# Sums of self attention on four column groups, values' product in blocks of 32 rows, half of the inverse copied by VectorE, maxima signalled tile by tile

### What does this kernel compute?

```python
q = jnp.einsum('bse,hed->bhsd', x, Wq) + bq[None, :, None, :]
k = jnp.einsum('bse,hed->bhsd', x, Wk) + bk[None, :, None, :]
v = jnp.einsum('bse,hed->bhsd', x, Wv) + bv[None, :, None, :]
scores = jnp.einsum('bhsd,bhtd->bhst', q, k) / jnp.sqrt(jnp.float32(DH))
scores = jnp.where(causal[None, None, :, :], scores, -jnp.inf)
attn = jax.nn.softmax(scores, axis=-1)
out = jnp.einsum('bhst,bhtd->bhsd', attn, v)
out = out.transpose(0, 2, 1, 3).reshape(x.shape[0], seq_len, NUM_HEADS * DH)
return out @ Wo + bo
```

### Which lines change?

The sums go to four blocks of 32 partitions: head h's queries 0 to 255 in block h, queries 256 to 511 in block 2+h, so that `su` is 256 columns wide and not 512. The values' product is written in the same blocks of 32 rows (head h, features 0 to 31 in block h, features 32 to 63 in block 2+h); `Wo` and `bv` are reordered on the host to match. Ln, Exp and the Newton step's first product work on 256 columns; its second step is done as two operations of 64 partitions x 256 columns, each writing its own half of `r_neg`, and two copies on VectorE fill the other halves. The first product is written to a new tile `r_err` and no longer over `su`. The maxima's semaphore is raised once for each query tile and the rows' DMAs wait for their own tile, in four pairs with four pairs of semaphores; `scores` waits in its second group for the row of tile 1 alone and in its third for that of tile 0.

```diff
+Q = D // 2
+QUARTER = [slice(Q * g, Q * (g + 1)) for g in range(4)]
...
-        ln_sum = sb("ln_sum", [128, S])
-        r_near = sb("r_near", [128, S])
+        ln_sum = sb("ln_sum", [128, S // 2])
+        r_near = sb("r_near", [128, S // 2])
+        r_err = sb("r_err", [128, S // 2])
...
-        su = banks[:, 7, :]
+        su = banks[:, 7, 0:S // 2]
...
+        NEEDS = ((3, 2), (1,), (0,))
...
             def scores(v, g):
...
-                    if (j, at) == GROUPS[g][0] and g < 2:
-                        for f in ((0, 1), (2,))[g]:
-                            pe.wait_ge(rows_in[f][v % 2], rows_of(v, f))
+                    if (j, at) == GROUPS[g][0]:
+                        for i in NEEDS[g]:
+                            pe.wait_ge(rows_in[i][v % 2], rows_of(v))
...
             def sums(v):
...
                 for h in (0, 1):
-                    mm(su[HALF[h], 0:T], ones64[:, :], p_of(v, 0, h, 0, T), start=True, stop=True)
+                    mm(su[QUARTER[h], 0:T], ones64[:, 0:Q], p_of(v, 0, h, 0, T), start=True, stop=True)
                 for h in (0, 1):
-                    last = mm(su[HALF[h], T:S], ones64[:, :], p_sum[:, v % 2, h, :], start=True, stop=True)
+                    mm(su[QUARTER[2 + h], :], ones64[:, 0:Q], p_sum[:, v % 2, h, T:3 * T], start=True, stop=True)
+                for h in (0, 1):
+                    last = mm(su[QUARTER[h], T:2 * T], ones64[:, 0:Q], p_sum[:, v % 2, h, 0:T], start=True, stop=True)
...
             def weigh(v):
...
-                    for h in (0, 1):
-                        last = mm(o_ps[HALF[h], j * T:S], v_nat[:, v // 2 % 2, j, v % 2, HALF[h]], p_of(v, j, h, 0, S - j * T),
-                                  start=(j == 0), stop=(j == NT - 1))
+                    for part in (0, 1):
+                        for h in (0, 1):
+                            last = mm(o_ps[QUARTER[2 * part + h], j * T:S],
+                                      v_nat[:, v // 2 % 2, j, v % 2, h * D + part * Q:h * D + (part + 1) * Q],
+                                      p_of(v, j, h, 0, S - j * T), start=(j == 0), stop=(j == NT - 1))
...
             def maxima(v, k):
...
-                last.then_inc(max_out, 1)
+                    last.then_inc(max_out, 1)
...
             def inverse(v):
...
-                V.tensor_tensor(su, su, r_near[:, :], ALU.mult).then_inc(err_out, 1)
+                V.tensor_tensor(r_err[:, :], su, r_near[:, :], ALU.mult).then_inc(err_out, 1)
...
-                V.scalar_tensor_tensor(out=r_neg[:, :], in0=su, scalar=2.0, in1=r_near[:, :],
-                                       op0=ALU.subtract, op1=ALU.mult).then_inc(neg_out, 1)
+                own = [r_neg[HALF[n], n * S // 2:(n + 1) * S // 2] for n in (0, 1)]
+                for n in (0, 1):
+                    V.scalar_tensor_tensor(out=own[n], in0=r_err[HALF[n], :], scalar=2.0, in1=r_near[HALF[n], :],
+                                           op0=ALU.subtract, op1=ALU.mult).then_inc(neg_out, 1)
+                for n in (0, 1):
+                    dve.wait_ge(neg_out, 2 * v + n + 1)
+                    V.tensor_copy(r_neg[HALF[1 - n], n * S // 2:(n + 1) * S // 2], own[n]).then_inc(spread_out, 1)
...
             def rows(v):
...
-                for k, fill in enumerate(FILLS):
-                    sp.wait_ge(max_out, 3 * v + k + 1)
-                    for i, _ in fill:
-                        for h in (0, 1):
-                            sp.dma_start(shift[h * D:h * D + 1, v % 2, i * T:(i + 1) * T].bitcast(f32),
-                                         neg_max[:, v % 2, h, i:i + 1].bitcast(f32)).then_inc(rows_in[k][v % 2], 16)
+                for i in (3, 2, 1, 0):
+                    sp.wait_ge(max_out, max_of(v, i))
+                    for h in (0, 1):
+                        sp.dma_start(shift[h * D:h * D + 1, v % 2, i * T:(i + 1) * T].bitcast(f32),
+                                     neg_max[:, v % 2, h, i:i + 1].bitcast(f32)).then_inc(rows_in[i][v % 2], 16)
```

More of the change, by code:

```diff
@@ L79, in self_attention @@
         q_done, k_done, v_done = sem("q_done"), sem("k_done"), sem("v_done")
-        rows_in = [[sem(f"rows_in{k}_{n}") for n in (0, 1)] for k in range(3)]
+        rows_in = [[sem(f"rows_in{i}_{n}") for n in (0, 1)] for i in range(NT)]
         max_done, st_done, o_done, sum_done = sem("max_done"), sem("st_done"), sem("o_done"), sem("sum_done")
@@ L83, in self_attention @@
         ln_out, near_out = sem("ln_out"), sem("near_out")
-        ql_out, kl_out, max_out, err_out, neg_out, o_out = (
-            sem("ql_out"), sem("kl_out"), sem("max_out"), sem("err_out"), sem("neg_out"), sem("o_out"))
+        ql_out, kl_out, max_out, err_out, neg_out, spread_out, o_out = (
+            sem("ql_out"), sem("kl_out"), sem("max_out"), sem("err_out"), sem("neg_out"), sem("spread_out"), sem("o_out"))
         x_nat_in, bias_done, keys_done, keys_hi_out, keys_out, bias_out, x_out, y_done, prep = (
@@ L104, in place, with rows_of, max_of @@
             return v // PAIRS, v % PAIRS
-        def rows_of(v, k):
-            return 32 * len(FILLS[k]) * (v // 2 + 1)
+        NEEDS = ((3, 2), (1,), (0,))
+        def rows_of(v):
+            return 32 * (v // 2 + 1)
+        def max_of(v, i):
+            return NT * v + NT - i
         def p_of(v, j, h, lo, hi):
@@ L125, in maxima @@
                 if v or k:
-                    pe.wait_ge(max_out, 3 * v + k)
+                    pe.wait_ge(max_out, NT * v + k)
                 for i, at in FILLS[k]:
@@ L324, in reciprocal @@
                 if v:
-                    act.wait_ge(neg_out, v)
+                    act.wait_ge(neg_out, 2 * v)
                 nc.scalar.activation(r_near[:, :], ln_sum[:, :], ACT.Exp, scale=-1.0).then_inc(near_out, 1)
@@ L345, in maxima @@
             def maxima(v, k):
-                if v >= 2:
-                    dve.wait_ge(rows_in[k][v % 2], rows_of(v - 2, k))
                 dve.wait_ge(max_done, 3 * v + k + 1)
                 for i, at in FILLS[k]:
+                    if v >= 2:
+                        dve.wait_ge(rows_in[i][v % 2], rows_of(v - 2))
                     n = (i + 1) * T
@@ L391, in inverse @@
                     dve.wait_ge(o_out, v)
-                V.scalar_tensor_tensor(out=r_neg[:, :], in0=su, scalar=2.0, in1=r_near[:, :],
-                                       op0=ALU.subtract, op1=ALU.mult).then_inc(neg_out, 1)
+                own = [r_neg[HALF[n], n * S // 2:(n + 1) * S // 2] for n in (0, 1)]
[5 more added lines that the diff above has]
+                    V.tensor_copy(r_neg[HALF[1 - n], n * S // 2:(n + 1) * S // 2], own[n]).then_inc(spread_out, 1)
             def normalise(v):
                 b, p = place(v)
-                dve.wait_ge(neg_out, v + 1)
+                dve.wait_ge(spread_out, 2 * v + 2)
                 dve.wait_ge(o_done, v + 1)
@@ L609, in rest_of_layer @@
         cols = lambda h: slice(TILES[h][0] * T, (TILES[h][-1] + 1) * T)
-        FREE = {"n0": (bias_out, 1), "n1": (keys_out, 1), "x0": (max_out, 3 * UNITS), "x1": (exp_out, 3 * UNITS),
+        FREE = {"n0": (bias_out, 1), "n1": (keys_out, 1), "x0": (max_out, NT * UNITS), "x1": (exp_out, 3 * UNITS),
                 "x2": (o_out, UNITS)}
@@ L911, in clear_values @@
             def clear_values():
-                pool.wait_ge(max_out, 3 * UNITS)
+                pool.wait_ge(max_out, NT * UNITS)
                 P.memset(vx[:, :, :, :, :], 0.0).then_inc(zeroed, 1)
@@ L1098 @@
     pairs = lambda w: w.transpose(1, 0, 2).reshape(E, PAIRS, 2 * D).transpose(1, 0, 2)
+    quarters = lambda w: w.reshape(PAIRS, 2, 2, Q, -1).transpose(0, 2, 1, 3, 4).reshape(PAIRS, 2 * D, -1)
     x = g["x"]
@@ L1106 @@
         "b_qk": np.stack([g["L0_attn_b" + n].reshape(PAIRS, 2 * D).T for n in "qk"], 1),
-        "b_v": g["L0_attn_bv"].reshape(PAIRS, 2 * D).T,
+        "b_v": quarters(g["L0_attn_bv"])[:, :, 0].T,
         "causal": mask,
@@ L1110 @@
         "x_nat": x.reshape(B, NT, T, E).transpose(2, 0, 1, 3),
-        "wo": g["L0_attn_Wo"].reshape(PAIRS, 2 * D, E).transpose(1, 0, 2),
+        "wo": quarters(g["L0_attn_Wo"]).transpose(1, 0, 2),
         "b_o": np.broadcast_to(g["L0_attn_bo"], (128, E)),
```

### What does the profiler show before the change?

The page is one execution under the profiler, slowest core; times in us unless marked ns, Lnnn a source line. Parts: engine busy times, 40 slices in busy tenths (PEclk is TensorE's granted clock), DMA queues, the critical chain, the costliest instruction groups (busy, mean ns, idle before and its releaser), DMA issues.

```text
span 426.5 us, 9900 instructions
## 1 busy us (share of the span) xinstructions
PE 385.7 (90%) x3698; PEld 274.1 (64%) x3698; DVE 307.5 (72%) x924; ACT 237.6 (56%) x352; POOL 239.8 (56%) x338
## 2 busy tenths in 40 slices
PE   3779999999999999999999999799999999998821
PEld 1567666776767776677766767577787776544410
DVE  0646887877887777887788877976535655689897
ACT  2335665556665566665666556464512155788941
POOL 3466876556665565655667556465824430231775
PEclk9989999999999999999999999999999999999985
DMA  8012011000000300000000000000000000000001
GB/s 259 12 6 54 3 15 27 4 8 5 5 1 5 100 2 2 3 4 1 2 3 2 2 2 3 0 2 2 3 1 2 2 0 2 2 2 2 25 26 51
DMA packets 41568, 6.96 MB, mean 16 GB/s; under 512 B 38320, under 2 KB 40240, under 8 KB 41392
## 3 DMA queue, kind: packets, MB, share of 16 engines
q1 hardware_dynamic: 41520, 6.32, 9.3%
HBM read 5.12 MB, written 1.05 MB: 14 GB/s over the span
## 4 chain that ended last, share of the span: by engine, by line
PE 64%; DVE 14%; ACT 7%; DMA 7%; issue 4%; SPq 3%; POOLq 0%; POOL 0%; DVEq 0%; ACTq 0%
PE banks L172 11%; PE banks L146 10%; PE banks L214 8%; PE banks L699 7%; DMA shift<-neg_max 6%; PE banks L152 4%; PE banks L191 4%; DVE unused L352 3%; PE banks L130 3%; PE banks L743 3%; PE banks L165 3%; SPq L523 3%; PE banks L756 3%; ACT q_hi L305 2%; PE banks L163 2%
## 5 line engine op out<-in xcount | busy, mean ns | idle before, releaser
L286 ACT ACTIVATE probs<-banks 128x768 f32<-128x768 f32 (+1 forms) x96 | 84.9, 884 | 114.1 <-PE banks L152 114.1
L352 DVE CUSTOM_DVE_ANT_0 unused<-banks,neg_mask 128x512 bf16<-128x512 f32 (+3 forms) x256 | 112.6, 487 | 38.8 <-PE banks L130 38.8
L451 POOL TENSOR_SCALAR_AFFINE_SELECT probs<-probs 128x256 f32<-128x256 f32 x128 | 51.2, 412 | 112.7 <-ACT probs L286 111.3
L172 PE MATMUL banks<-probs,v_nat 128*64 128x256 f32 (+3 forms) x512 | 74.4, 433 | 0.0
L172 PEld LDWEIGHTS banks<-probs,v_nat 128*64 128x64 f32 x512 | 36.6, 137 | 45.3 <-issue 40.5
L152 PE MATMUL banks<-shift,ones_r 64*128 64x256 f32 (+3 forms) x256 | 42.9, 329 | 6.7 <-DMA shift<-neg_max 6.6
L898 POOL TENSOR_TENSOR rstd<-var_e,halves 128x4 f32<-128x4 f32 (+1 forms) x16 | 14.4, 898 | 60.1 <-DVE var_e L974 59.8
L146 PE MATMUL banks<-q_hi,k_hi 64*128 64x256 f32 (+3 forms) x256 | 43.5, 334 | 1.7 <-ACT probs L286 1.7
L361 DVE SCALAR_TENSOR_TENSOR q_lo<-banks,bias_qk,q_hi 128x512 fp32r<-128x512 f32 x32 | 24.0, 751 | 25.8 <-ACT q_hi L305 25.8
L146 PE MATMUL banks<-q_hi,k_lo 64*128 64x256 f32 (+3 forms) x256 | 41.9, 321 | 0.0
L146 PE MATMUL banks<-q_lo,k_hi 64*128 64x256 f32 (+3 forms) x256 | 41.8, 320 | 0.0
(11 more groups left out here) (125 smaller groups left out, 826.1 us busy)
## 6 DMA issues: line engine op xcount, KB each, us to landing
shift<-neg_max SPq DMA_DIRECT2D x256, 0.5 KB, 2.0
attn_t<-w_qkv SPq DMA_DIRECT2D x1, 1344.0 KB, 7.0
attn_t<-xT SPq DMA_DIRECT2D x4, 256.0 KB, 7.2
x_s<-x_nat SPq DMA_DIRECT2D x1, 1024.0 KB, 5.1
wo_s<-wo SPq DMA_DIRECT2D x1, 512.0 KB, 3.9
out<-y_out SPq DMA_DIRECT2D x2, 256.0 KB, 3.1
out<-y_out SPq DMA_DIRECT2D x4, 128.0 KB, 1.7
neg_mask<-causal SPq DMA_DIRECT2D x1, 256.0 KB, 3.8
```

Source lines behind the costliest of these rows:

```text
L172: last = mm(o_ps[HALF[h], j * T:S], v_nat[:, v // 2 % 2, j, v % 2, HALF[h]], p_of(v, j, h, 0, S - j * T), start=(j == 0), stop=(j == NT - 1))
L286: nc.scalar.activation(probs[:, v % 2, AT[j]:AT[j] + 2 * n].rearrange("p (h s) -> p h s", h=2), st[:, :, 0:n], ACT.Exp, scale=D ** -0.5).t ...
L352: last = V.tensor_tensor_reduce(out=unused[:, h, at:at + n], in0=mx[:, h, at:at + n], in1=neg_mask[:, S - n:S], scale=-1.0, scalar=3.0e38, ...
L451: return nc.gpsimd.affine_select(out=blk, in_=blk, compare_op=ALU.is_ge, fill=0.0, base=0, pattern=pattern + [[1, T]], channel_multiplier=-1)
```

### What were the times without the change?

| what | before |
|---|---|
| time, median of 3 runs | 430.34 us |
| profiled execution: its own span | 426.5 us |
| TensorE matmul busy (PE) | 385.7 us, 90% |
| VectorE busy (DVE) | 307.5 us, 72% |
| GpSimd busy (POOL) | 239.8 us, 56% |
| ScalarE busy (ACT) | 237.6 us, 56% |
| chain that ended last, by engine | PE 64%, DVE 14%, ACT 7%, DMA 7%, issue 4% |
| the same chain, by line | L172 11%, L146 10%, L214 8%, shift<-neg_max DMA 6% |

### What happened to the run time?

New time over old: 1.0517, so slower.

The kernel after takes 452.25 us (median of 4 runs, 451.75 to 452.84) against 430.47 us before (4 runs, 429.15 to 431.91): ratio 1.0517, 95% interval 1.0484 to 1.0551. It is slower by 5%, 22 us. The ratios given in this document are not the quotients of the two medians and differ from them by up to 0.3%. The profiled execution of the kernel after spans 449.9 us.

A forecast was written before the change was run, and what follows sets the result against it. The prediction took TensorE to bound the kernel where the change acts. It summed 430.3 - 6.6 (rows' DMA wait) + 3 (TensorE) + 1.5 (VectorE) = 428.2 us, within 420 to 436; slower by over 0.3% had chance 0.32.

The forecast's parts named there:

- TensorE's wait for the rows' DMA: Self attention, shift matmul waiting for the rows' DMA: 6.6 us over the kernel, all counted as removed.
- TensorE: the sums save 0.15 us a unit, the product grows by 0.25, net +3 us.: TensorE's sums and values' product: net +0.1 us a unit, about +3 us over 32 units.
- The floor of 0.055 us a record: Product's short tiles on TensorE: near 0.055 us a record, so eight for the last key tile take 0.45 us, not about 0.22.
- VectorE: five operations cost 0.2 us more than two: VectorE's inverse up to the normalisation: some 0.2 us more, while shorter Ln and Exp hand over 0.16 us earlier.
- what is left delays the next unit's maxima by under 0.1 us, about +1.5 us in all: Remaining VectorE delay after the earlier Ln and Exp handover: under 0.1 us on the next unit's maxima, about +1.5 us in all.
- The price of a 256-column operation, 0.41 us: VectorE's inverse: 256 columns take about 0.41 us where 512 took 0.70.
- The strongest way to a slower kernel: 32-column records cost 0.067 us each, product grows 0.4 us a unit, longer VectorE run holds back maxima: 438 us.

### Why was the prediction wrong?

The forecast was 428 us, a small gain, with 438 us as the worst named way; the kernel took 452 us, 22 us more than before. The main cause is on VectorE: the inverse of the sums became so long that TensorE waits for the normalised output in nearly every unit, 28 times and 32.1 us over the kernel. Two parts make it up. The first, 24.5 us: the change writes the Newton step's first product to an SBUF tile, so that the second step reads two SBUF tiles and is held until GpSimd's 1.28 us addition ends. With that product put back into PSUM alone the kernel took 427.9 us. The second, 21 us: the two copies, 0.64 us a unit, with almost no slack to absorb them. Without them as well (half of the inverse left out) it took 406.8 us.

- *TensorE's wait for the rows' DMA, "I count all 6.6 us as removed."* Right in the main. The maxima's part alone, put on the kernel before, gave 421.7 us against 429.2, 7.5 us less, and the wait in the trace fell from 6.6 to 1.0 us.
- *TensorE: the sums save 0.15 us a unit, the product grows by 0.25, net +3 us.* That four blocks of 32 columns run side by side held. The sizes were wrong and so was the sign. The sums went from 0.91 to 0.46 us and the product stayed at 2.3 us with twice the records. The floor of 0.055 us a record came from fp32r matmuls with weights of 64 x 128; it did not apply to weights of 128 x 32, twelve of whose records started within 0.46 us (0.038 us each). The weight loads of those two forms average 186 and 110 ns; whether that is the reason was not tested. The gain was 0.45 us a unit, 14 us over 32 units, which agrees with 421.7 - 406.8 = 15 us between the maxima alone and everything but held steps and copies.
- *VectorE: five operations cost 0.2 us more than two, and "what is left delays the next unit's maxima by under 0.1 us, about +1.5 us in all."* This is the step that failed, in its size and in its path. From the start of the Newton step's first product to that of the normalisation it took 2.85 us where it had taken 1.46. The 0.2 us does not even follow from the forecast's own prices: five operations of 0.41 us are 0.65 us more than two of 0.70. The price of a 256-column operation, 0.41 us, was right (0.42 us, or 0.43, wherever nothing held it), but it was taken from operations that read PSUM, and the diff's new `r_err` tile was not read as a change of operands. The first of the two second steps took 1.27 us, ending 0.28 us after GpSimd's addition. With GpSimd's addition cut to 2 x 8 columns and VectorE's instructions unchanged, the median of the second steps was 0.42 us and the kernel took 427.0 us. The shorter Ln and Exp did hand over in time: VectorE waited for them once, where it had waited 14 times. Even without the hold that stretch is 2.01 us, 0.55 longer than before and not 0.2. And the delay reached TensorE by another way than the one named: its matmuls waited 32.1 us for the normalised output and 1.5 us for the maxima.
- *What hangs on the path.* The forecast treated TensorE and VectorE as two small separate terms. They meet at one wait: the sums' 0.45 us bring TensorE earlier to the place where it needs the output that VectorE brings later. Most of the slack that might have hidden the copies was gone: of their 0.64 us, 0.53 show in the distance from one unit's product to the next (8.69 us against 8.16, medians), and of the hold's 0.85 us, 0.84 (9.53 against 8.69). The copies' total of 21 us holds more than 0.53 us a unit: at the end of the self attention TensorE waited 2.27 us, and in the stretch after it, at a granted clock of 0.58 (nearer the lower level, 1.2 GHz), 16 matmul records took 3.65 us in place of 2.05.
- *The strongest way to a slower kernel* (438 us) named records at 0.067 us on TensorE, which did not happen, and a longer run of VectorE operations that holds back the maxima. The run was longer, but it was the output and not the maxima that TensorE waited for.

Step by step from one run to the next the pieces are -7.5 (maxima) - 15 (sums, and all that is not copies or hold) + 21 (copies) + 24.5 (held step) = +23, against +22 measured. They are differences between neighbouring runs, so they have to add up to about the whole; that they do is no further proof, and each holds for this order of the steps alone. On the kernel before, the same operand moved into SBUF cost 2.2 us and not 24.5.

The Trainium skill states the rule that bears on the main cause (SBUF — State Buffer, "Who interferes with whom"): a VectorE instruction with two SBUF inputs contends with a GpSimd instruction that reads SBUF, the later one waits until the other has finished, and one with at most one SBUF input outside the two-port modes does not contend. This case's traces agree on all three: 1.27 us and an end 0.28 us after GpSimd's with two SBUF inputs, 0.42 us under a running GpSimd addition with one in PSUM. With two and GpSimd out of the way it took 0.42 us as well.

### What carries over to other kernels?

When a change moves a VectorE intermediate from PSUM to SBUF, look at what GpSimd is doing at that moment: a two-input operation that then has both inputs in SBUF can be held for the rest of GpSimd's instruction; here an operation half as wide took 1.27 us where the wider one had taken 0.69. Before pricing a longer chain on one engine, find the wait at which it meets the engine that the same change makes faster; the two terms are not independent there. And a bundle of edits should be timed in parts: here one part alone was worth 1.9%, and one operand cost 5.7%, while in the kernel before, with slack at that place, the same move of an operand cost 0.6%.

### What did the runs show of the hardware?

- The held operation ended 0.28 us after GpSimd's at 256 columns on 64 partitions and 0.55 us after it at 512 columns on 128, in 28 units of either run. Where nothing holds it, 256 more columns cost 0.27 us (0.42 and 0.69 us); so the rest fits the work on the columns all done after GpSimd's end. That is worked out and not shown by itself.
- A `scalar_tensor_tensor` with two fp32 SBUF inputs and GpSimd out of the way takes as long as one with an input in PSUM: 0.421 against 0.422 us, 64 x 256.
- fp32 matmuls in blocks of 32 output columns showed no price for twice the records in the values' product: 32 records of 512 to 128 columns span 2.33 us, 16 records in blocks of 64 spanned 2.32 us.
- VectorE copies of 64 x 256 fp32 from one half of the partitions to the other take 0.61 us for two.
